# Fourth chunk's step: all four early query and key tiles ahead of the xq turn and the output projection

**Trace summary.** The page is one execution under the profiler, slowest core; times in us unless marked ns, Lnnn a source line. Parts: engine busy times, 40 slices in busy tenths (PEclk is TensorE's granted clock), DMA queues, the critical chain, the costliest instruction groups (busy, mean ns, idle before and its releaser), DMA issues.

```text
span 1500.0 us, 56364 instructions
## 1 busy us (share of the span) xinstructions
PE 1457.8 (97%) x23324; PEld 1366.0 (91%) x23324; DVE 1144.2 (76%) x2363; ACT 640.0 (43%) x1124; POOL 723.2 (48%) x822
## 2 busy tenths in 40 slices
PE   9889999999999999999999999999999999999998
PEld 7888998999999999899999999999999999999987
DVE  8787678677777777778777777777778777778767
ACT  5433443444443434433444443444444343443433
POOL 4313554545544535454445554535555544555543
PEclk9999999999999999999999999999999999999999
DMA  5101244453553544444454453544444354443410
GB/s 171 30 6 43 77 142 121 108 160 112 146 152 95 136 133 139 125 124 130 118 154 116 142 148 91 147 133 141 126 142 135 99 165 113 143 142 110 123 51 15
DMA packets 188887, 176.36 MB, mean 118 GB/s; under 512 B 16224, under 2 KB 174944, under 8 KB 188640
## 3 DMA queue, kind: packets, MB, share of 16 engines
q1 hardware_dynamic: 188640, 172.75, 39.4%
HBM read 89.59 MB, written 83.10 MB: 115 GB/s over the span
## 4 chain that ended last, share of the span: by engine, by line
PE 35%; DMA 15%; DVE 13%; issue 12%; POOL 9%; SPq 8%; ACT 3%; POOLq 0%; DVEq 0%; ACTq 0%
PE bank L659 28%; DMA hq_away<-hq_blocks 5%; DMA keys_away<-key_stage 3%; DMA attn<-attn_away 3%; SPq L592 3%; POOL attnT_lo L1592 3%; DMA attn_away<-probs 2%; SPq L575 2%; DVE attn L1962 2%; PE bank L795 2%; POOL hqT_lo L1604 2%; DVE hq_blocks L2039 2%; DMA hq<-hq_away 2%; PE bank L746 2%; DVE h_scaled L1816 2%
## 5 line engine op out<-in xcount | busy, mean ns | idle before, releaser
L659 PE MATMUL bank<-xT_hi,wqk_hi 128*128 128x256 f32 x1024 | 211.7, 288 | 5.8 <-ACT qkT L1185 2.9
L1592 POOL TENSOR_TENSOR attnT_lo<-attn,attnT_hi 128x1024 fp32r<-128x1024 f32 x58 | 155.4, 2680 | 124.0 <-ACT attnT_hi L1272 123.9
L659 PE MATMUL bank<-xT_hi,wqk_lo 128*128 128x256 f32 x1024 | 203.9, 280 | 0.0
L659 PE MATMUL bank<-xT_lo,wqk_hi 128*128 128x256 f32 x1024 | 203.7, 280 | 0.0
L1185 ACT ACTIVATE qkT<-bank 128x512 f32<-128x512 f32 x256 | 147.3, 589 | 76.9 <-PE bank L659 76.7
L1652 POOL TENSOR_SCALAR qkT<-qkT 128x512 f32<-128x512 f32 x256 | 158.1, 631 | 37.9 <-ACT qkT L1185 36.5
L659 PEld LDWEIGHTS bank<-xT_hi,wqk_hi 128*128 128x128 f32 x1024 | 157.6, 189 | 10.2 <-issue 7.2
L659 PEld LDWEIGHTS bank<-xT_hi,wqk_lo 128*128 128x128 f32 x1024 | 156.9, 189 | 0.0
L659 PEld LDWEIGHTS bank<-xT_lo,wqk_hi 128*128 128x128 f32 x1024 | 156.8, 188 | 0.0
L1631 POOL TENSOR_TENSOR xq<-x_scaled,x_scale 128x256 f32<-128x256 f32 x64 | 48.7, 761 | 218.6 <-DVE x_scaled L1818 218.4
L1322 ACT ACTIVATE silu<-bank 128x352 f32<-128x352 f32 x128 | 58.3, 455 | 203.8 <-PE bank L659 203.8
(11 more groups left out here) (220 smaller groups left out, 3803.5 us busy)
## 6 DMA issues: line engine op xcount, KB each, us to landing
attn<-attn_away SPq DMA_DIRECT2D x232, 128.0 KB, 3.2
hq_away<-hq_blocks SPq DMA_DIRECT2D x58, 384.0 KB, 3.0
hq<-hq_away SPq DMA_DIRECT2D x232, 96.0 KB, 2.2
keys_away<-key_stage SPq DMA_DIRECT2D x41, 512.0 KB, 2.9
key_stage<-keys_away SPq DMA_DIRECT2D x164, 128.0 KB, 3.1
attn_away<-probs SPq DMA_DIRECT2D x58, 256.0 KB, 3.1
attn_away<-probs SPq DMA_DIRECT2D x116, 128.0 KB, 3.1
x_in<-in_L_attn_x SPq DMA_DIRECT2D x32, 256.0 KB, 3.1
```

The source lines that it names most:

```text
L659: at = pe.matmul(dst, lhs_at(kt), rhs_at(kt), start=first and kt == 0, stop=last and kt == k_tiles - 1)
L1592: pool.tensor_tensor(by_raw_attn(attnT_lo), attn_raw, by_raw_attn(attnT_hi).bitcast(F32), ALU.subtract).then_inc(attnT_ready, 2)
```

**Old kernel.**

| what | value |
|---|---|
| three timed runs | 1503.27, 1502.93, 1497.36 us; median 1502.93 |
| profiled execution | 1501.72 us; span of its profile 1500.0 us; granted clock 0.997 |
| PE busy | 1457.8 us, 97% |
| PEld busy | 1366.0 us, 91% |
| DVE, ACT, POOL busy | 1144.2 us (76%), 640.0 us (43%), 723.2 us (48%) |
| DMA | 176.36 MB, mean 118 GB/s |

**Computes.**

```python
xn = layernorm(x)
q, k, v = relu(heads(xn @ Wq)) + 0.001, relu(heads(xn @ Wk)) + 0.001, heads(xn @ Wv)
context = cumsum(k[..., :, None] * v[..., None, :], over tokens)
attn = q . context / (q . cumsum(k))
x = x + attn @ Wo + bo
xq = fp4(layernorm(x))
h = silu(xq @ fp4(w_gate).T) * (xq @ fp4(w_up).T)
x = x + fp4(h) @ fp4(w_down).T
```

**Modification.** For c = 3, TensorE makes four query and key tiles, then turns xq of chunk g-2, then projects the attention of chunk g-1; two entries of the bank table trade places (xq takes bank 1, the fourth tile bank 0). ScalarE takes the high part of xq and the second layer norm behind the fourth tile. GpSimd takes the low part of the attention ahead of xq's scaling, and adds the second epsilon ahead of the h scaling and the layer norm's power behind the fourth. VectorE blocks the attention right behind its normalization, and the sum of x and its variance come behind xq's low part and the blocking of hq. For c = 1 the odd step stays as it was. In even steps whose keys go through DRAM, ScalarE takes the high part of xq ahead of that of the attention.

```diff
--- before.py
+++ after.py
@@ -299,13 +299,13 @@
             "x": [(0,), (), (7,), ()],
             "scores": [(5, 3), (3, 6), (6, 2), (2, 5, 7, 3)],
             "k": [(1, 6), (4, 7), (0, 1), ()],
-            "xq": [(4,), (4,), (5,), (0,)],
+            "xq": [(4,), (4,), (5,), (1,)],
             "v": [(2, 7), (5, 0), (7, 3), (6, 0)],
             "kv": [(0, 1), (3, 4), (4, 5), ()],
             "av": [(3, 4, 5, 6), (6, 7, 1, 2), (6, 7, 0, 1), (1, 2, 4, 5)],
             "gate_up": [(7, 4, 5, 0), (7, 3, 5, 2), (5, 3, 6, 4), (4, 5, 3, 7)],
             "late_kv": [(), (1, 2), (3, 4), (0, 1)],
-            "qk": [(), (5, 0, 5, 6, 4, 6, 0, 1), (), (7, 3, 7, 1, 6, 1, 2, 4)],
+            "qk": [(), (5, 0, 5, 6, 4, 6, 0, 1), (), (7, 3, 7, 0, 6, 1, 2, 4)],
             "wo": [(3,), (2,), (6,), (2,)],
             "down": [(1,), (5,), (2,), (7,)],
         }
@@ -1054,10 +1054,12 @@
                 for n in range(2):
                     if project:
                         project_qk(b, c, u + 1, 2 * n + (c == 1 and n == 0), 2 * n + 2)
-                    if turned_late and n == 0:
-                        if is_late(g - 1):
+                    if turned_late and n == (c == 3):
+                        if is_late(g - 1) and c == 1:
                             project_out(*divmod(g - 1, CHUNKS), g - 1)
                         turn_xq(b, c, g - 2)
+                        if is_late(g - 1) and c == 3:
+                            project_out(*divmod(g - 1, CHUNKS), g - 1)
                 turn_weights(jobs_at(g, "project"))
                 if down_step(g - 4) == g:
                     down(*divmod(g - 1, CHUNKS), g - 4)
@@ -1403,13 +1405,14 @@
                 high_x(c, u + 1)
                 if g in SENT_KEYS:
                     keys_by_tokens(b, c)
+                    high_xq(g - 2)
                 if g - 1 in SENT_ATTN:
                     high_sent_attn(g - 1)
                 if g > WARM:
                     square_h(g - 3)
                 if g not in SENT_KEYS:
                     keys_by_tokens(b, c)
-                high_xq(g - 2)
+                    high_xq(g - 2)
                 evacuate_v(c, u + 1, 0, 1 - c // 2)
                 if not is_late(g - 1):
                     normalize_x2(g - 1)
@@ -1439,10 +1442,15 @@
                     act.wait_ge(av_done, 2 * (g + 1))
                 relu_qk(c, u + 1, 0)
                 relu_qk(c, u + 1, 1)
-                high_xq(g - 2)
+                if c == 1:
+                    high_xq(g - 2)
                 relu_qk(c, u + 1, 2)
-                normalize_x2(g - 1)
+                if c == 1:
+                    normalize_x2(g - 1)
                 relu_qk(c, u + 1, 3)
+                if c == 3:
+                    high_xq(g - 2)
+                    normalize_x2(g - 1)
                 square_x(g - 1)
                 silu_of(g - 2, 0)
                 silu_of(g - 2, 1)
@@ -1709,16 +1717,23 @@
 
             def odd_step(b, c):
                 g, u = CHUNKS * b + c, UNITS * b + c // 2
-                if is_late(g - 2):
+                if is_late(g - 2) and c == 1:
                     scale_x(g - 2)
                 low_sent_attn(g - 1)
+                if is_late(g - 2) and c == 3:
+                    scale_x(g - 2)
                 low_sent_hq(g - 4)
                 add_eps(u + 1, 0)
+                if c == 3:
+                    add_eps(u + 1, 1)
                 scale_h(g - 3)
-                rstd_2(g - 1)
-                add_eps(u + 1, 1)
+                if c == 1:
+                    rstd_2(g - 1)
+                    add_eps(u + 1, 1)
                 add_eps(u + 1, 2)
                 add_eps(u + 1, 3)
+                if c == 3:
+                    rstd_2(g - 1)
                 if exists(u + 2, ALL_HALVES):
                     rstd_1(u + 2)
                 scale_x(g - 1)
@@ -2209,15 +2224,26 @@
                 round_h(g - 3)
                 normalize(g, 0)
                 normalize(g, 1)
-                add_x(g - 1)
-                variance(g - 1)
-                low_xq(g - 2)
-                block_hq(g - 3)
-                block_attn(g)
-                begin_x(g - 1)
-                residual(g - 4)
-                if g + 1 in SENT_KEYS:
-                    block_keys(g + 1)
+                if c == 1:
+                    add_x(g - 1)
+                    variance(g - 1)
+                    low_xq(g - 2)
+                    block_hq(g - 3)
+                    block_attn(g)
+                    begin_x(g - 1)
+                    residual(g - 4)
+                    if g + 1 in SENT_KEYS:
+                        block_keys(g + 1)
+                else:
+                    block_attn(g)
+                    low_xq(g - 2)
+                    block_hq(g - 3)
+                    add_x(g - 1)
+                    variance(g - 1)
+                    residual(g - 4)
+                    if g + 1 in SENT_KEYS:
+                        block_keys(g + 1)
+                    begin_x(g - 1)
                 if exists(u + 2, ALL_HALVES):
                     ln1_begin(u + 2, c // 2)
                     dve.wait_ge(ln1_stats, u + 3)
```

**Predicted.** The prediction took TensorE, busy 97% of the span, as the bound; 1502.9 us less about 4 for the projection's wait for the attention's low part gave 1499 us, range 1492 to 1505.

**After the run.** Change in run time: +1.1%.

The changed kernel took 1515.19 us (1514.11 to 1520.54) against 1502.16 us for the kernel before: a ratio of 1.0109, 95% interval 1.0077 to 1.0141. It is slower by about 1.1%, some 16 us by the ratio and 13.0 us by the medians.

The account below looks back on a forecast made before the run.

Parts of the forecast that it names:

- TensorE bounds the kernel, and only its idle time can be won: Whole kernel: TensorE is busy 97% of the span, its products stay the same, so only its idle time can be won.
- The projection's wait for the attention's low part goes, about 4 us: Output projection's last pass: starts 0.31 us late for the attention's low part, 14 times; the wait goes altogether, about 4 us.
- No new wait of TensorE: Changed step: VectorE's sum of x moves nearly 3 us later, no TensorE wait hangs on it; the sum adds no new wait.
- The other waits, such as 7.9 us for v, stay or shift a little: Other steps: TensorE's remaining waits, such as 7.9 us for v, were expected to stay or shift a little.
- The strongest way to the slower side: Behind the fourth tile: next steps' masks or v copies come late, 0.6 us in 14 sequences, 8.4 us, about 1507 us.
- VectorE normalizes the attention earlier: VectorE, idle 2.30 us for the attention's low part before, would normalize the attention earlier and send it earlier.
- The layer norm chain ends about where it did: VectorE's sum of x moves behind the projection, nearly 3 us later, yet the layer norm chain ends about where it did.

**Why the prediction was wrong.**

The kernel went from 1502.16 to 1515.19 us. The main cause is a new wait of TensorE: in the fourth chunk's step the third query and key tile shares PSUM bank 7 with the first, and must wait until ScalarE has copied the first out. That copy stands in ScalarE's queue behind the high part of hq, whose data comes back from DRAM. The wait was 1.74 us in the step that was taken apart and 26.5 us in 15 places over the kernel. With the third tile in another bank, one number changed, the ratio to the kernel before went from 1.0109 to 0.9987; with the bank kept and the copy put ahead of the high part of hq, to 0.9986.

- **TensorE bounds the kernel, and only its idle time can be won.** Right: its busy time changed by 3.2 us of 1458, the span by 13.6.
- **The projection's wait for the attention's low part goes, about 4 us.** Right that it goes: the weight loads' wait fell from 6.5 us in 14 places to 0.5 in one. The size may be high: of the matmuls' own idle time it was 3.0 us in 9 places. No run measured this gain by itself.
- **No new wait of TensorE.** This is the step that failed. The forecast of 1499 us put new waits at nothing. The prediction looked at what the projection's last pass needed, and did not ask what the tiles needed that move up. It had to walk the bank table: the four tiles take banks 7, 3, 7, 0, so the third reuses the first's bank with a single tile between. The trace of the kernel before had the price. Two tiles take 2.93 us (742.55 to 745.48). ScalarE's high part of hq started at 745.47, and its first copy ended near 746.76 (the pair started at 746.22 and took 1.07 us), 1.29 us after it. A third tile at 745.48 would have waited about 1.3 us. That step is one of the earliest: over the 14 steps of this kind the high part of hq started on average 3.29 us after the first product and here 2.92. An estimate with the average is 3.29 + 1.29 - 2.93, about 1.65 us a step or 23 us in 14. Measured were 24.8 us in these 14 steps, 1.31 to 3.24 each; the fifteenth wait, 1.73 us early in the kernel, stood there before the change too, with 1.58.
- **The other waits, such as 7.9 us for v, stay or shift a little.** Missed, to the good side: with the high part of xq ahead of that of the attention in the even steps, the matmuls' wait for v fell from 7.9 us in 10 places to none in the list. This is the main reason why a new wait of some 24 us cost only 13.6 us of span. No run took this part of the change back by itself, but the wait stayed away in all four variants of the changed kernel that were run.
- **The strongest way to the slower side.** It put new waits at masks or v copies of the next steps, 0.6 us in each of 14 sequences, and gave 1507 us. Slower was right, but not for that reason: the waits for v shrank, and the loss lies inside the changed step, 1.77 us a sequence.
- **VectorE normalizes the attention earlier.** It did not: the normalization began 5.28 us after the step's first product (751.70 less 746.42) against 5.10 before (747.65 less 742.55), and on average over the 14 steps at 5.15 against 5.21. GpSimd's low part did run earlier, but VectorE's step on x_scaled beside it took 2.48 us, not 0.43. It is no cause of TensorE's loss: with GpSimd's old order and the third tile in another bank VectorE was quick again, and the ratio was 1.0023 instead of 0.9987.
- **The layer norm chain ends about where it did.** It did not: ScalarE normalized x 13.42 us after the step's first product against 9.86 before. In the changed kernel no wait of TensorE in the list hangs on it. With TensorE's order and bank table of before and the other engines' new orders, the kernel took 1.0047 of the time before and the down product waited 7.6 us for a low part of hq that came 1.60 us later.

What is not settled: the two gains, about 3 us for the low part and 8 us for v, are not seen in full in the time. With the third tile in another bank the matmuls' waits came to 12.5 us instead of 20.8, and TensorE's busy time to 2.2 us more, but the ratio of 0.9987 is only about 2 us of 1500, and its interval (0.9965 to 1.0009) takes in no gain at all.

**What to carry to other kernels.**

When work is moved out from between two products, ask what it was hiding, and for each product that moves up look up its output buffer, the last user of that buffer, and what that user's engine has queued ahead of it. An engine with 57% idle time, as ScalarE here, can still hold a buffer if its in-order queue is parked at a DMA. Orders of several engines that were changed together have to be judged together: here the companions were harmless with the new TensorE order, once the third tile found its bank free (ratio 0.9987), and cost 0.5% with the old. A price read from one step of a trace should be read from the others too: the step used here had the high part of hq 0.37 us earlier than the average.

**What the runs showed of the hardware.**

A step of VectorE that reads two tensors in SBUF took almost six times its time beside a GpSimd operation that had started 0.20 us ahead of it. From the timeline of the changed kernel:

```profile
746.61 2.40 POOL L1600 TENSOR_TENSOR attnT_lo<-attn,attnT_hi 128x1024 fp32r<-128x1024 f32 x1 [6.80 <-ACT attnT_hi L1274]
746.81 2.48 DVE L1831 SCALAR_TENSOR_TENSOR x_scaled<-x_square,x_scaled 128x256 f32<-128x256 bf16 x1 [0.25 <-ACT x_square L1316]
749.32 0.43 DVE L1833 SCALAR_TENSOR_TENSOR x_scaled<-x_square,x_scaled 128x256 f32<-128x256 bf16 x1
```

VectorE's step ended at 749.29, 0.28 us after GpSimd's at 749.01, and the next one of the same shape took 0.43. Over all 64 steps of that line (the kernel before, then the changed one; busy us and mean ns behind the bar):

```profile
L1816 DVE SCALAR_TENSOR_TENSOR x_scaled<-x_square,x_scaled 128x256 f32<-128x256 bf16 x64 | 26.9, 420 | 2.2 <-ACT x_square L1314 1.9
```

```profile
L1831 DVE SCALAR_TENSOR_TENSOR x_scaled<-x_square,x_scaled 128x256 f32<-128x256 bf16 x64 | 55.7, 870 | 3.4 <-ACT x_square L1316 2.8
```

That is 28.8 of the 36.9 us by which VectorE's busy time grew. The Trainium skill, page "SBUF — State Buffer", section "Who interferes with whom", says that a VectorE instruction with two SBUF inputs contends with a GpSimd instruction that reads SBUF, that the port pair they share is an exclusive lock, and that issue order decides who blocks. The trace agrees: 2.48 us is about the 2.20 that GpSimd still had to run and a good part of the 0.43 that the step takes alone.

The other order is in the kernel before, where GpSimd makes the same low part but starts 0.41 us into a VectorE step of this kind:

```profile
744.15 1.20 DVE L1818 SCALAR_TENSOR_TENSOR h_scaled<-h_square,h_scaled 128x704 f32<-128x704 bf16 x1
744.56 3.06 POOL L1592 TENSOR_TENSOR attnT_lo<-attn,attnT_hi 128x1024 fp32r<-128x1024 f32 x1
```

Here it is GpSimd's operation that took longer, 3.06 us instead of 2.40, by 0.66 of the 0.79 us that VectorE still had to run.
